# A fused graph network on one core: the order of two steps on VectorE in the first pass, and the depth and lag of the scatters in the last stage

## The edit

In the first pass the list of VectorE has `residual` (lag 4) ahead of `mix` (lag 2) instead of behind it. In the last stage the output tile has four buffers instead of two (with one semaphore each), `add_rows` on GpSimd has lag 0 instead of 1, and `scatter_out` has lag product_lag + 4 = 7 instead of product_lag + 2 = 5.

```diff
                     in_slots(dve, NG, [..., (factors_again, 12),
-                                       (third_sum, 11), (mix, 2), (residual, 4), (second_sum, 5)], U)
+                                       (third_sum, 11), (residual, 4), (mix, 2), (second_sum, 5)], U)
...
+                turns = {n: 4 if n == "out" else 2 for n in stores}
                 for n in stores:
-                    tile[n] = ph.sb(f"out_{n}", [P, 2, GN, RW if gat and n == h_name else D])
-                stored = {n: [(...)(f"stored_{n}{b}") for b in range(2)] for n in stores}
+                    tile[n] = ph.sb(f"out_{n}", [P, turns[n], GN, RW if gat and n == h_name else D])
+                stored = {n: [(...)(f"stored_{n}{b}") for b in range(turns[n])] for n in stores}
...
-                    out_norm = Norm(ph, "out_ln", U, r2, 2, tile["out"], 2)
+                    out_norm = Norm(ph, "out_ln", U, r2, 2, tile["out"], 4)
...
-                    again_ = 2 * k + u // 2
-                    if reused(again_):
-                        eng.wait_ge(stored[n][u % 2], (16 * GN if n == "out" else 16) * again_)
+                    used_before = (U // turns[n]) * k + u // turns[n]
+                    if reused(used_before):
+                        eng.wait_ge(stored[n][u % turns[n]], (16 * GN if n == "out" else 16) * used_before)
...
-                                in_=tile["out"][:, u % 2, j, :], ...).then_inc(stored["out"][u % 2], 16)
+                                in_=tile["out"][:, u, j, :], ...).then_inc(stored["out"][u], 16)
                     if tail:
-                        straight(SG, [(add_rows, 1), (scatter_out, product_lag + 2)], U)
-                        for b in range(2):
-                            pool.wait_ge(stored["out"][b], 16 * GN * ((SG - b + 1) // 2))
+                        straight(SG, [(add_rows, 0), (scatter_out, product_lag + 4)], U)
+                        for b in range(4):
+                            pool.wait_ge(stored["out"][b], 16 * GN * ((SG - b + 3) // 4))
```

More of the change, by code:

```diff
@@ L1924, in slot_pass @@
                 landed = {n: [ph.sem(f"in_{n}{b}") for b in range(DEEP)] for n in loads}
+                turns = {n: 4 if n == "out" else 2 for n in stores}
                 for n in stores:
-                    tile[n] = ph.sb(f"out_{n}", [P, 2, GN, RW if gat and n == h_name else D])
-                stored = {n: [(ph.gather_sem if n == "out" else ph.sem)(f"stored_{n}{b}") for b in range(2)] for n in stores}
+                    tile[n] = ph.sb(f"out_{n}", [P, turns[n], GN, RW if gat and n == h_name else D])
+                stored = {n: [(ph.gather_sem if n == "out" else ph.sem)(f"stored_{n}{b}") for b in range(turns[n])] for n in stores}
                 r = ph.sb("r", [P, 2, GN, D])
@@ L1981, in scatter_out @@
                                 out=out[:, :], out_offset=bass.IndirectOffsetOnAxis(ap=t["scatter_idx"][:, c:c + 1], axis=0),
-                                in_=tile["out"][:, u % 2, j, :], in_offset=None, bounds_check=NP - 1, oob_is_err=False).then_inc(stored["out"][u % 2], 16)
+                                in_=tile["out"][:, u, j, :], in_offset=None, bounds_check=NP - 1, oob_is_err=False).then_inc(stored["out"][u], 16)
                     if tail:
-                        straight(SG, [(add_rows, 1), (scatter_out, product_lag + 2)], U)
-                        for b in range(2):
-                            pool.wait_ge(stored["out"][b], 16 * GN * ((SG - b + 1) // 2))
+                        straight(SG, [(add_rows, 0), (scatter_out, product_lag + 4)], U)
+                        for b in range(4):
+                            pool.wait_ge(stored["out"][b], 16 * GN * ((SG - b + 3) // 4))
                     elif helped:
```

## The computation

```python
# x: (50000, 256) f32; 25000 edges src->dst, sorted by dst
x = _layernorm(x + L0(x))   # GCN: xw = x@W; segment sum; relu((..)@W1+b1) @ W2 + b2
x = _layernorm(x + L1(x))   # edge-featured GAT, 8 heads
x = _layernorm(x + L2(x))   # two self-looped GATs, 4 heads, relu between
x = _layernorm(x + L3(x))   # two blocks x + relu(gcn(layer_norm(x))), then x @ Wp.T + bp
```

## Baseline

| | |
|---|---|
| median of 3 runs | 9056.3 us (9055.63 to 9061.21) |
| the profiled execution | 9068.39 us, span 9066.6 us |
| PE / DVE / ACT / POOL busy | 60% / 54% / 41% / 46% of the span |
| DMA | 1823.89 MB, mean 201 GB/s |
| mean granted TensorE clock | 0.798 of full speed |

### One profiled run, no edit

One profiled execution on the slowest core, in us unless ns is written; L12 is line 12 of the kernel. 1 busy time (PEld: TensorE's weight loads), 2 busy tenths in 40 slices (PEclk: granted clock), 3 DMA queues, 4 the chain that ended last, 5 costly groups with the idle time before them and its releaser, 6 DMA issues. The chain is left out here.

```text
span 9066.6 us, 105533 instructions
## 1 busy us (share of the span) xinstructions
PE 5446.2 (60%) x26204; PEld 4293.2 (47%) x26204; DVE 4851.0 (54%) x12539; ACT 3728.2 (41%) x7706; POOL 4152.2 (46%) x3512
## 2 busy tenths in 40 slices
PE   1892028888888799999799237005400860760566
PEld 0781016666666688888677126004400540540334
DVE  6100237666777677777611666056237963853544
ACT  0351126777777655555422026003200862552222
POOL 1775766555555355555577113610340236016444
PEclk9896559999999999999988568557755875885776
DMA  1671356566666455555466477658757865975553
GB/s 48 193 253 51 109 181 203 197 198 205 207 211 213 163 194 190 196 188 194 147 195 195 157 256 296 198 180 299 250 164 257 321 228 195 339 253 190 220 181 133
DMA packets 623021, 1823.89 MB, mean 201 GB/s; under 512 B 104876, under 2 KB 240306, under 8 KB 622606
## 3 DMA queue, kind: packets, MB, share of 16 engines
q1 hardware_dynamic: 494398, 1558.12, 48.6%
q0 software_dynamic: 126016, 255.86, 10.5%
q10 hardware_dynamic: 2448, 8.23, 0.3%
HBM read 945.66 MB, written 884.01 MB: 202 GB/s over the span
## 5 line engine op out<-in xcount | busy, mean ns | idle before, releaser
L1787 PE MATMUL second_ps_h<-w,second_t 128*128 128x256 f32 x3136 | 714.6, 381 | 16.6 <-DVE second_x_late L1904 7.1
L1483 POOL DMA_INDIRECT first_got<-sums,first_xw_in x392 | 398.3, 1016 | 595.7 <-PE first_ps_t L1509 472.0
L1787 PEld LDWEIGHTS second_ps_h<-w,second_t 128*128 128x128 f32 x3136 | 583.6, 191 | 92.1 <-issue 11.7
L1555 PE MATMUL first_ps_h<-wa,first_at 128*128 128x264 f32 x1568 | 423.8, 430 | 184.6 <-DVE first_x_in L1668 170.9
L1762 POOL TENSOR_TENSOR second_x<-second_h3a_out,b_all 128x1024 f32<-128x1024 f32 x98 | 232.2, 2369 | 654.2 <-DVE second_x L1898 609.3
L1071 DVE SCALAR_TENSOR_TENSOR sum_run<-sum_run,not_first_d,sum_rows 128x256 f32<-128x256 f32 x588 | 284.9, 485 | 354.9 <-ACT sum_rows L1032 283.1
L1544 PE MATMUL first_ps_h<-w,first_zt 128*128 128x256 f32 x1568 | 453.6, 413 | 0.0
L1085 PE MATMUL sum_carry<-sum_run,carry_mat_d 128*128 128x256 f32 x6 | 3.7, 715 | 744.6 <-DVEq L1074 744.6
L1555 PEld LDWEIGHTS first_ps_h<-wa,first_at 128*128 128x128 f32 x1568 | 324.3, 212 | 266.2 <-issue 132.8
L989 POOL DMA_INDIRECT sum_rows<-h3b,loc x196 | 188.9, 964 | 482.7 <-DVEq L1042 423.3
L1787 PE MATMUL second_ps_h<-wp,second_tp 128*128 128x256 f32 x1568 | 361.8, 384 | 43.2 <-DVE second_h3a_out L1876 37.6
(11 more groups left out here) (428 smaller groups left out, 17073.2 us busy)
## 6 DMA issues: line engine op xcount, KB each, us to landing
sums<-sum_run SPq DMA_DIRECT2D x112, 896.0 KB, 4.0
x<-first_x_out SPq DMA_DIRECT2D x196, 512.0 KB, 3.8
xw<-project_rows SPq DMA_DIRECT2D x98, 528.0 KB, 3.0
first_xw_in<-xw SPq DMA_DIRECT2D x98, 528.0 KB, 4.3
h2a<-first_h2a_out SPq DMA_DIRECT2D x98, 528.0 KB
h2b<-first_h2b_out SPq DMA_DIRECT2D x98, 528.0 KB, 2.7
project_x<-in_x SPq DMA_DIRECT2D x98, 512.0 KB
first_x_in<-in_x SPq DMA_DIRECT2D x98, 512.0 KB, 6.5
```

Of the source, the lines that this page charges most:

```text
L1483: nc.gpsimd.indirect_dma_start(out=got[:, b, j, :], out_offset=None, in_=sums[:, :], in_offset=bass.IndirectOffsetOnAxis(ap=xw_in[:, b, j, ...
L1555: last = nc.tensor.matmul(ps_h[:, j, 0:RW], at[:, s, c, j * P:(j + 1) * P], wa[:, c, :], start=c == 0, stop=c == 1)
L1787: last = nc.tensor.matmul(buf[:, j // 2, (j % 2) * D:(j % 2 + 1) * D], v[:, c, j * P:(j + 1) * P], w[:, c, :], start=c == 0, stop=c == 1)
```

## A guess before measuring

The prediction saw TensorE waiting for `residual` in the first pass and a one-group ring across engines in the last stage as the bounds. Savings of 115 + 205 = 320 us gave 9056 - 320 = 8736 us, range 8655 to 8855.

## Timing with the edit

Run time went down by 4.9%.

The changed kernel took 8617.6 us (median of 4 runs, 8590.8 to 8629.1) against 9058.8 us (9055.6 to 9063.7) of the kernel before in the same comparison: a ratio of 0.951, 95% interval 0.9495 to 0.9525, 441 us less. That is faster, as forecast, but by more than the range of 8655 to 8855 us allowed.

A forecast was written before the change was run, and what follows sets the result against it.

The forecast's parts named there:

- The two mechanisms: First pass: TensorE's product a waits for `residual` behind `mix`; last stage: a ring across engines advances one group per turn.
- both terms of the sum: Savings expected: 115 us in the first pass and 205 us in the last stage, together 320 us.
- First pass, the mechanism: Product a needs banks `residual` empties; with `residual` ahead of `mix`, it should finish about when the turns do.
- First pass, the size: First pass: 115 us saved of TensorE's 158.3 us wait for `residual`.
- Last stage, the mechanism: Last stage: scatter, `add_rows`, VectorE and ScalarE wait in a ring; new lags stretch it over four groups, so throughput decides.
- a ring: Last stage: each turn through GpSimd, VectorE and ScalarE advances one group, 13.1 us a group.
- Last stage, the size: Last stage: 8.8 us a group expected instead of 13.1, 4.3 x 48 = 205 us saved.
- The clock that was feared: Last stage: granted clock, 0.71 before, expected to cost a little; less gain if it stayed low.
- The prediction's other figure: Last stage: GpSimd's busy time gives 6.1 us a group, about 7.5 with its issue gaps.
- The way to slower: Later `mix` delays first-pass turn and gather 3 us a group, DMA contention eats last-stage gain: about 9100 us; slower 0.02.

## Review

### Why the prediction was right in direction and too small

The two mechanisms were named before the run and the runs confirm both; both terms of the sum were too small. The main cause of the measured 441 us is that two chains across engines were broken by order alone: `residual` no longer behind `mix` (200 us by itself), and GpSimd's `add_rows` no longer behind a scatter that needs the VectorE step just before it (the last stage's part gave 244 us by itself). No work was removed.

- **First pass, the mechanism.** The prediction said that product a waits for the banks that `residual` empties, and that `residual` stood behind `mix`. Right: with this order changed alone the kernel took 8859.4 us instead of 9059.4, and TensorE's idle time before product a fell from 184.6 us to 52.1. With `mix` put at the head of VectorE's list instead, earlier and not later, the kernel took 8871.8 us: what counts is that `mix` leaves the place between product z and `residual`.
- **First pass, the size: this step failed.** 115 us were taken; 200 us came. Two errors lie in it. The wait was read from a stretch of the pass (158.3 us between 1500 and 3000 us; the pass runs from 1299 to 3100) and then cut by a quarter; over the whole pass TensorE idled 184.6 us before product a, and the changed kernel saved 136 of them. And the wait was priced as idle time only, so that the slower matmuls behind it stood at nothing: the 1568 matmuls of product a took 423.8 us before and 374.9 after, 48.9 us more. 136 + 49 = 185 us, of the 197 us by which the pass became shorter in the profiles; some 11 us of the rest are other work of TensorE, whose busy time fell by 60 us in all. The trace had a sign of it before the run: a mean of 430 ns, where the shortest and the median of these matmuls are 386 ns.
- **Last stage, the mechanism.** The prediction described a ring: scatter waits for ScalarE's rows, `add_rows` behind the scatter, VectorE behind `add_rows`, ScalarE behind VectorE's factors, one group per turn. Right: with `add_rows` one slot earlier as the only edit the stage fell from 632.3 to 365.5 us; with four output buffers as the only edit it stayed at 629.3 us, and its waits nearly as they were. Of the three things done to the stage, one was enough; and the other two together, without it, were enough as well (353.8 us).
- **Last stage, the size: this step was off by less.** 8.8 us a group were expected, as scatters and clock should cost something over the 7.6 us of the stage before; 7.7 us came, so the cost was next to nothing. The scatters spanned 629 us before and 368 after, 261 us less where 205 were taken (4.3 x 48 is 206); the last-stage part alone gave 244 us. The clock that was feared (0.71) rose to 0.91 without being touched, as TensorE's waits for VectorE ahead of the products fell from 212.6 to 59.0 us. That the pace came out as that of the stage before is in part luck: there the DMA share was 0.97, here it is 0.79, and what sets the pace is VectorE (busy 338 of 376 us). The prediction's other figure, 7.5 us a group for GpSimd with its issue gaps, was right: with only `add_rows` moved GpSimd was busy or between two scatters for 360 of 365 us, 7.6 us a group. It did not serve as the term.
- **The way to slower.** A later `mix` holding up the next turn, and DMA contention taking the last stage's gain: neither came. TensorE waited 33.5 us for the rows of `mix` where it had waited 32.1. The DMA share in the last stage went from 0.47 to 0.79, and GpSimd waited for loads of the summed rows 24 us in all.

Not tried: product a with its wait and without the lower clock, so the 49 us are read from the durations, not from a run that isolates them.

What is left of the last stage's time in the changed kernel is mostly VectorE's, with GpSimd close behind. VectorE's first step there reads the rows that GpSimd has added, with two operands in SBUF. In the changed kernel GpSimd runs ahead, and its addition for a later group falls on that step:

```profile
8412.09 2.34 POOL L1969 TENSOR_TENSOR gcn_out_in_agg<-gcn_out_in_agg,gcn_out_in_h 128x1024 f32<-128x1024 f32 x1 [0.78 <-DMA gcn_out_in_agg<-sums]
...
8412.83 3.07 DVE L2154 SCALAR_TENSOR_TENSOR gcn_out_r<-gcn_out_in_agg,dis_d,b_all 128x256 f32<-128x256 f32 x4
```

With only `add_rows` moved, VectorE mostly starts after the addition (it waits for it in 43 of the 44 groups between 8400 and 8765 us), and the same four instructions take 1.67 us:

```profile
8500.50 2.37 POOL L1968 TENSOR_TENSOR gcn_out_in_agg<-gcn_out_in_agg,gcn_out_in_h 128x1024 f32<-128x1024 f32 x1
...
8503.02 1.67 DVE L2153 SCALAR_TENSOR_TENSOR gcn_out_r<-gcn_out_in_agg,dis_d,b_all 128x256 f32<-128x256 f32 x4 [0.65 <-POOL gcn_out_in_agg L1968]
```

VectorE was busy 338 us in the stage of the changed kernel and 293 us there, and the stage took 376.5 and 365.5 us. That the overlap costs these 11 us is argued, not shown: with scatters at lag 7 and `add_rows` at lag 1 the overlap is there too, if less of it (these instructions took 630 ns in the mean, 480 with only `add_rows` moved), and the stage took 353.8 us in its one run. Nor would VectorE alone bring much more: in the run with only `add_rows` moved, where most of the overlap is gone, the pace was GpSimd's.

### What to carry to other kernels

When every engine keeps a fixed order of steps, write down what each step waits for and count how many groups one turn of the ring spans. Here one group in the ring meant 13.1 us a group; with two, three and four it was 7.6, 7.3 and 7.7 us, about the engines' own work, so more than two brought nothing. Try a lag before you add buffers. And price a wait of TensorE over the whole stage at idle time plus the slower matmuls behind it: compare the mean duration with the median of the same line. Count the wait once: a weight load and its matmul can each have a row for the same one.

### What the runs showed of the hardware

- **A wait of some 3 us cost TensorE half as much again in the work behind it.** After 3.24 us of idle time product a took 5.49 us, at a granted clock of 0.69; after 1.16 us it took 3.80, without a gap 3.73. Not every wait of two or three microseconds did so: in the kernel before 28 of the 89 groups whose product a can be read as one row took over 5 us, and waits of 2.4 us stand ahead of 3.80 and of 5.49 us alike. The longest of its matmuls took 780 ns, the median 386: the two levels of the granted clock, 1.2 and 2.4 GHz. The granted clock was 0.95 to 0.98 over the first pass before, and 1.00 over most of it after. The Trainium skill, TensorE: Matmul & The Clock Gate, in its section on HAM oscillation, tells of such a loss in a matmul kernel, whose TensorE falls to the lower clock in every wait for the DMA; the trace agrees in kind, with a wait for VectorE in place of one for the DMA, and in some of the waits only.
- **A small VectorE instruction can last as long as GpSimd's large one.** A 128x4 step took 2.35 us beside GpSimd's 2.37 us addition, and 0.16 us alone. The Trainium skill, SBUF — State Buffer, in its section on the two separate sides, says that VectorE, with two SBUF inputs, and GpSimd take a shared port pair as an exclusive lock, each for a whole instruction; the trace agrees: GpSimd started first (1991.31 against 1991.36 us), and the two ended at 1993.68 and 1993.71 us.
- **An untouched stage differs between executions.** The same instructions of the `gat_in` stage took 346.2, 347.5 and 346.4 us at a granted clock of 0.86 to 0.87 (the kernel before, and it with the first pass's or the last stage's part alone), and 324.1, 320.9, 320.6 and 322.3 us at 0.93 to 0.95 (the changed kernel, and the kernel before with only `add_rows` moved, with only four output buffers, and with `mix` at the head of the list). With four buffers and scatters at lag 7 but `add_rows` at lag 1 it lay between, 339.0 us at 0.89. So up to 27 us of a difference between two single profiles can come from there, and totals of a single run are to be read with that in mind. Why an execution takes one or the other stays open.
